# A graph layer's segment sums on one core: VectorE's steps written out, five PSUM banks, and the first layer in one place

## What was changed

VectorE's dense steps become a Python loop, so that counts and addresses are constants in the program. Each step reads its bases at fixed places behind additions (`READ_AT`), the first four of the next step included. One-hot batches are made at other places, now behind the addition of the group and no longer ahead of it. The bank of `ps_nm` becomes a fifth segment bank after its first use, with the order of banks in a table, and the vectors of the prologue go through `ps_h[0]`. The first layer of a block stands in one place behind group 14: both x parts, then both e parts. Both statistics follow addition 16.

```diff
-AT_INVERSE, AT_MEANS, AT_HIDDEN, AT_STATISTICS = (8, 9, 10), 11, (13, 14), (15, 16)
+AT_INVERSE, AT_MEANS, AT_HIDDEN, AT_STATISTICS = (8, 9, 10), 11, 14, 16
-CHUNK = 4
 BATCHES = [(0, 4), (4, 8), (8, 12), (12, 16), (16, 17)]
-MAKE_AT = {0: [(0, 2)], 4: [(0, 3), (0, 4)], 9: [(1, 0)], 13: [(1, 1)]}
-MAKE_FIRST = {0: [(0, 1)], 1: [(0, 2)], 4: [(0, 3), (0, 4)], 9: [(1, 0)], 13: [(1, 1)]}
+MAKE_FIRST = {-1: (0, 1), 0: (0, 2), 3: (0, 3), 4: (0, 4), 5: (1, 0), 12: (1, 1)}
+MAKE_AT = {0: (0, 2), 3: (0, 3), 4: (0, 4), 5: (1, 0), 12: (1, 1)}
+READ_AT = {3: (0, 4, 8), 5: (0, 8, 12), 9: (0, 12, 17), 12: (1, 0, 4)}
+BANKS = [0, 1, 2, 3, 0, 1, 4, 2, 3, 0, 1, 4, 2, 0, 1, 3, 4]
-def bank_of(j):
-    return j % 4 if j < 8 else (j - 8) % 3
-        seg = [ctx.enter_context(nc.psum_tensor(f"seg{k}", [P, 512], fp32)) for k in range(4)]
+        seg = [ctx.enter_context(nc.psum_tensor(f"seg{k}", [P, 512], fp32)) for k in range(5)]
-        ps_nm = ctx.enter_context(nc.psum_tensor("ps_nm", [P, 512], fp32))
+        ps_nm = seg[4]
...
-            def hidden(d, j):
+            def hidden(d):
+                pe.wait_ge(s_hbs, 1)
                 pe.wait_ge(s_xT, 16 * d + 16)
-                hidden_x(d, j, xT[:, :])
-                hidden_e(d, j)
+                for j in range(2):
+                    hidden_x(d, j, xT[:, :])
+                for j in range(2):
+                    hidden_e(d, j)
...
-                    if j in AT_HIDDEN:
-                        hidden(b - 1, AT_HIDDEN.index(j))
+                    if j == AT_HIDDEN:
+                        hidden(b - 1)
...
-            def step(b, dense):
-                at = bases(b, 0, CHUNK)
+            def step(b, dense, at):
+                if not dense:
+                    one_hots(b, MAKE_FIRST[-1][1])
+                later = []
                 for j in range(GPB):
-                    for ahead, batch in (MAKE_AT if dense else MAKE_FIRST).get(j, []):
-                        one_hots(b + ahead, batch)
-                    if j % CHUNK == CHUNK // 2 and len(at) < GPB:
-                        at = at + bases(b, len(at), min(len(at) + CHUNK, GPB))
                     add_group(b, j, at[j])
...
+                    make = (MAKE_AT if dense else MAKE_FIRST).get(j)
+                    if make:
+                        ahead, batch = make
+                        if not dense and (ahead, batch) == (1, 1):
+                            dve.wait_ge(s_dloc, 3)
                         one_hots(b + ahead, batch)
-                    if j in AT_INVERSE:
+                    if dense and j in AT_INVERSE:
                         block_inverse(b - 1, AT_INVERSE.index(j))
-                    if j == AT_MEANS:
+                    if dense and j == AT_MEANS:
                         block_means(b - 1)
-                    if j in AT_STATISTICS:
-                        block_statistics(b - 1, AT_STATISTICS.index(j))
+                    if dense and j == AT_STATISTICS:
+                        block_statistics(b - 1, 0)
+                        block_statistics(b - 1, 1)
...
+                    if j in READ_AT:
+                        ahead, a, z = READ_AT[j]
+                        row = bases(b + ahead, a, z)
+                        if ahead:
+                            later = row
+                        else:
+                            at = at + row
+                return later
             with dve.If(fl == 0):
-                step(0, False)
+                at = step(0, False, bases(0, 0, 4))
                 hidden_constant()
-                with dve.Fori(1, NB) as b:
-                    step(b, True)
-                at = bases(NB, 0, REST)
+                for b in range(1, NB):
+                    at = step(b, True, at)
```

More of the change, by code:

```diff
@@ L46 @@
 assert GPB * GE * NB * P <= E * P and E * NPB // N // GE == GPB
-assert MARGIN <= AT_INVERSE[0] and AT_INVERSE[-1] < AT_MEANS < AT_HIDDEN[0] and AT_HIDDEN[-1] < AT_STATISTICS[0]
+assert MARGIN <= AT_INVERSE[0] and AT_INVERSE[-1] < AT_MEANS < AT_HIDDEN < AT_STATISTICS
 assert NG == 2 * PAIRS and 0 < REST <= min(PARTS[0][1], FIRST, LEAD) and ACC_W >= N + W
-def bank_of(j):
-    return j % 4 if j < 8 else (j - 8) % 3
 def earlier_user(j):
     i = j - 1
-    while bank_of(i % GPB) != bank_of(j):
+    while BANKS[i % GPB] != BANKS[j]:
         i -= 1
@@ L567, in group @@
                     for a, z in HALVES:
-                        ins = pe.matmul(seg[bank_of(j)][a:z, 0:WM], ring_s[j][s][:, a:z], streamed,
+                        ins = pe.matmul(seg[BANKS[j]][a:z, 0:WM], ring_s[j][s][:, a:z], streamed,
                                         start=s == 0, stop=s == SLOTS - 1)
@@ L581, in transpose_vectors @@
                 pe.wait_ge(s_vec, 16 * 5)
-                pe.transpose(ps_nm[:, 0:7], vec_rows[:, :], ident[0:7, 0:7]).then_inc(s_vecT, 1)
+                pe.transpose(ps_h[0][:, 0:7], vec_rows[:, :], ident[0:7, 0:7]).then_inc(s_vecT, 1)
             def hidden_of_u():
@@ L588, in hidden_of_u @@
                 for j in range(2):
-                    ins = pe.matmul(ps_nm[:, 8 + j:9 + j], w1u[:, j * P:(j + 1) * P], vecs[0:DU, 6:7],
+                    ins = pe.matmul(ps_h[0][:, 8 + j:9 + j], w1u[:, j * P:(j + 1) * P], vecs[0:DU, 6:7],
                                     start=True, stop=True)
@@ L621, in step @@
                         pe.wait_ge(s_edge[starts[j]], 16 * b + 16)
+                    if not dense and j == BANKS.index(4):
+                        pe.wait_ge(s_dloc, 3)
                     group(b, j)
@@ L665, in _ @@
                 with pe.Fori(0, NB - 1) as d:
-                    hidden(d, 0)
-                    hidden(d, 1)
+                    hidden(d)
                 pe.wait_ge(s_final, 1)
@@ L803, in take_vectors @@
                 dve.wait_ge(s_vecT, 1)
-                dve.tensor_copy(vecs[:, :], ps_nm[:, 0:7]).then_inc(s_vecs, 1)
+                dve.tensor_copy(vecs[:, :], ps_h[0][:, 0:7]).then_inc(s_vecs, 1)
             def hidden_constant():
@@ L809, in hidden_constant @@
                 dve.wait_ge(s_hb, 1)
-                dve.tensor_tensor(hb[:, :], ps_nm[:, 8:10], vecs[:, 0:2], ALU.add).then_inc(s_hbs, 1)
+                dve.tensor_tensor(hb[:, :], ps_h[0][:, 8:10], vecs[:, 0:2], ALU.add).then_inc(s_hbs, 1)
             def centre_weights(part):
@@ L886, in add_group @@
                 window = acc[:, ds(at, W)]
-                ins = dve.tensor_tensor(window, window, seg[bank_of(j)][0:R, 0:W], ALU.add)
+                ins = dve.tensor_tensor(window, window, seg[BANKS[j]][0:R, 0:W], ALU.add)
                 ins.then_inc(s_final if final else s_acc, 1)
-            def step(b, dense):
-                at = bases(b, 0, CHUNK)
+            def step(b, dense, at):
+                if not dense:
+                    one_hots(b, MAKE_FIRST[-1][1])
+                later = []
@@ L909, in step @@
-                    if j in AT_INVERSE:
+                    add_group(b, j, at[j])
+                    if not dense and j == 2:
+                        dve.wait_ge(s_dcol_rest, 16)
+                        local_dst(GPB + FIRST, NG)
+                    make = (MAKE_AT if dense else MAKE_FIRST).get(j)
[3 more added lines that the diff above has]
+                            dve.wait_ge(s_dloc, 3)
+                        one_hots(b + ahead, batch)
@@ new lines, in step @@
+                    if not dense and j in AT_CENTRE:
+                        centre_weights(AT_CENTRE.index(j))
+                    if not dense and j == 13:
+                        take_vectors()
+                    if j in READ_AT:
[6 more added lines that the diff above has]
+                return later
```

## The program it belongs to

```python
# x: 6250 x 128, edge_attr_96: 106250 x 96, dst sorted, W1: 288 x 256, W2: 256 x 128
sums = segment_sum(edge_attr, dst, num_segments=n)
cnt = segment_sum(ones, dst, num_segments=n)
e_aggr = sums / maximum(cnt, 1.0)
h = concatenate([x, e_aggr, u[batch]], axis=1) @ W1 + b1
mu, var = mean(h, axis=0), mean((h - mu) ** 2, axis=0)
h = relu((h - mu) * rsqrt(var + 1e-5) * gamma + beta)
x = layernorm(x + h @ W2 + b2)
```

## Where the time went without the edit

| What | Value |
|---|---|
| median of 3 runs | 255.77 us (255.56 to 258.16) |
| profiled execution: its own time, its span | 257.25 us, 255.5 us |
| TensorE busy (matmuls) | 210.0 us, 82% of the span |
| VectorE busy | 152.0 us, 59% |
| ScalarE, GpSimd busy | 79.9 us (31%), 47.9 us (19%) |
| segment matmuls: idle time ahead of them | 28.1 us, 25.4 of it ended by the additions of VectorE |
| additions: idle time ahead of them | 69.9 us, 60.9 of it ended by the segment matmuls |
| mean granted TensorE clock | 0.956 of full speed |

### Its profile

One profiled execution on the slowest core, in us unless ns is written; L12 is line 12 of the kernel. 1 busy time (PEld: TensorE's weight loads), 2 busy tenths in 40 slices (PEclk: granted clock), 3 DMA queues, 4 the chain that ended last, 5 costly groups with the idle time before them and its releaser, 6 DMA issues.

```text
span 255.5 us, 10067 instructions
## 1 busy us (share of the span) xinstructions
PE 210.0 (82%) x3678; PEld 154.4 (60%) x3679; DVE 152.0 (59%) x502; ACT 79.9 (31%) x224; POOL 47.9 (19%) x51
## 2 busy tenths in 40 slices
PE   5887789798797987979879798798797968899980
PEld 1687747557476574665746648557465455399870
DVE  2776656646757467464784646726746432757783
ACT  2001313232122330322313213233032131589971
POOL 8300303003030030300302103003030040015441
PEclk9689999999999999999999999989999797999995
DMA  5999995849849588495794966838846100003333
GB/s 146 372 355 354 322 304 183 287 154 316 292 127 321 165 263 308 118 363 170 214 304 131 355 218 188 288 136 281 284 137 199 41 8 3 0 1 126 123 123 132
DMA packets 34109, 52.45 MB, mean 205 GB/s; under 512 B 1742, under 2 KB 29256, under 8 KB 34096
## 3 DMA queue, kind: packets, MB, share of 16 engines
q1 hardware_dynamic: 33222, 51.72, 61.1%
q10 hardware_dynamic: 874, 0.55, 0.8%
HBM read 49.07 MB, written 3.20 MB: 205 GB/s over the span
## 4 chain that ended last, share of the span: by engine, by line
PE 41%; DVE 21%; issue 19%; ACT 9%; DVEq 7%; DMA 2%; ACTq 0%
PE seg L568 18%; PE ps_h L601 9%; PE ps_h L596 7%; ACT cnt_rows L467 6%; DVE onehot L759 6%; PE seg L707 5%; DVE acc L887 5%; DVE meanT L863 4%; DVEq L877 3%; DMA D<-in_dst_rows 2%; ACT ring L505 1%; DVE stats L870 1%; DVEq L887 1%; DVEq L885 1%; DVEq L884 1%
## 5 line engine op out<-in xcount | busy, mean ns | idle before, releaser
L568 PE MATMUL seg<-onehot,ring 128*33 128x66 f32 (+1 forms) x3328 | 122.7, 227 | 28.1 <-DVE acc L887 25.4
L568 PEld LDWEIGHTS seg<-onehot,ring 128*33 128x33 f32 (+1 forms) x3328 | 108.5, 126 | 57.2 <-DVE acc L887 36.7
L887 DVE TENSOR_TENSOR acc<-acc,seg 97x40 f32 x208 | 39.6, 190 | 69.9 <-PE seg L568 60.9
L759 DVE TENSOR_TENSOR onehot<-ps_ft,dloc 128x640 f32<-128x640 f32 (+1 forms) x61 | 42.6, 715 | 3.4 <-issue 2.3
L406 POOL TENSOR_TENSOR x_mid<-x_blk,x_mean 128x512 f32<-128x512 f32 x12 | 12.5, 1040 | 170.8 <-ACT x_junk L449 170.8
L456 ACT ACTIVATE hT<-ps_h,hb 128x512 f32 (+1 forms) x24 | 16.5, 688 | 87.3 <-PE ps_h L601 87.3
L467 ACT ACTIVATE cnt_rows<-acc 1x512 f32 x33 | 20.7, 627 | 44.3 <-DVE acc L887 44.1
L601 PE MATMUL ps_h<-meanT,w1e 96*128 96x512 f32 x48 | 27.1, 651 | 1.1
L596 PE MATMUL ps_h<-xT,w1x 128*128 128x512 f32 x44 | 26.1, 677 | 0.0
L707 PE MATMUL seg<-w2c,ring 128*128 128x128 f32 (+1 forms) x196 | 24.1, 279 | 1.1 <-DVE ring L1002 0.7
L707 PEld LDWEIGHTS seg<-w2c,ring 128*128 128x128 f32 (+1 forms) x196 | 22.7, 191 | 2.7 <-issue 2.6
(11 more groups left out here) (99 smaller groups left out, 87.7 us busy)
## 6 DMA issues: line engine op xcount, KB each, us to landing
ring<-in_edge SPq DMA_DIRECT2D x37, 776.0 KB, 4.5
ring<-in_edge SPq DMA_DIRECT2D x12, 970.0 KB, 5.2
x_blk<-in_x SPq DMA_DIRECT2D x12, 256.0 KB, 4.5
out<-xc SPq DMA_DIRECT2D x12, 256.0 KB, 2.0
xT<-in_xt SPq DMA_DIRECT2D x11, 256.0 KB, 4.4
D<-in_dst_rows SPq DMA_DIRECT2D x1, 416.0 KB
dcols<-in_dst_cols SPq DMA_DIRECT2D x1, 374.0 KB, 7.2
xT_end<-in_xt SPq DMA_DIRECT2D x1, 309.0 KB
```

The lines of the kernel that those rows point to most:

```text
L568: ins = pe.matmul(seg[bank_of(j)][a:z, 0:WM], ring_s[j][s][:, a:z], streamed, start=s == 0, stop=s == SLOTS - 1)
L759: dve.tensor_tensor(dest, nodes, where, ALU.is_equal).then_inc(s_oh, z - a)
L887: ins = dve.tensor_tensor(window, window, seg[bank_of(j)][0:R, 0:W], ALU.add)
```

## Measured

Change in run time: -12.1%.

The changed kernel takes 225.71 us (median of 4 runs, 224.79 to 227.16) where the kernel before took 256.95 us (median of 4): a ratio of 0.8791, 95% interval 0.8715 to 0.8867.

What follows compares the result with a forecast made beforehand. TensorE bounds the steady dense blocks, busy 13.87 of 16.33 us. Shorter waits (1.28) and one restart less (0.15) save 1.4 us a block, 15 us over eleven: 255.8 - 15 = 241 us, between 232 and 251.

Steps and rivals of the forecast that it cites:

- The idle time that goes: Steady dense blocks: of 2.48 us of TensorE gaps 1.2 stay, so 1.28 us a block are saved.
- The waits left: New order of a dense block: about 0.4 us at group 5 and about 0.4 each at groups 13 and 14.
- `meanT` would be covered: First layer: both x parts (2.2 us) ahead of the first e part cover the 1.08 us of meanT.
- The busy time: Steady dense blocks: TensorE, busy 13.87 of 16.33 us, is the bound.
- one restart: First layer in one place: one restart of the group pipeline goes, about 0.15 us a block.
- Written-out steps: VectorE's dense steps: constant counts remove register steps between additions, and base reads stand behind long operations; no separate size.
- The way to the other side: VectorE's longer code: eight 16 KB packets each stop it 3 us, 24 us, about 265 us; slower by over 1%: 0.08.
- The DMA share: Steady dense blocks: the transfers' share rises from 0.73 to about 0.80, still no bound.

## Afterwards

### Why the forecast had the direction right and the size wrong

The forecast was 241 us, 232 to 251; the kernel takes 225.71 us. The main cause of the gain: VectorE hands banks back, and `meanT` over, in time for TensorE to go on, so that 15 of a block's 17 groups run in one stretch. A steady dense block went from 16.33 to 13.60 us, 2.73 less where the forecast had 1.4. In the profiled executions the ten blocks behind the first account for 29.3 of the 32.5 us by which the span fell.

No single part carries this. Undone singly in the changed kernel, four banks give 234.22 us, the first layer in two places 238.18, VectorE's loop 233.85 and the old places of one-hots and reads 240.16. A steady block is then 0.70, 1.05, 0.67 and 1.13 us longer, 3.55 together for a gain of 2.73, since the parts meet in the same waits. Alone in the kernel before, written-out steps took 10.9 us off (0.89 a steady block), and the first layer in one place only 2.8 (0.51 a steady block). (Beside these six the kernel before took 256.01 us, beside the changed kernel 256.95.) Banks or one-hot places alone were not tried.

- **The idle time that goes: about right.** The forecast took 1.28 of 2.48 us of waits out of a block. TensorE's idle time went from 2.46 us (16.33 less 13.87 busy) to 1.04 (13.60 less 12.56), so 1.42. The waits left were forecast as 0.4 us each at groups 5, 13 and 14; the trace has 0.49 and 0.50 at groups 13 and 14 and none in TensorE's matmul rows at group 5, where the weight loads waited 0.19. That `meanT` would be covered held as well.
- **The busy time: the term that failed.** The forecast took TensorE's 13.87 us busy as the bound and allowed 0.15 us for one restart. It fell by 1.31 us with the same matmuls. One group alone takes 0.68 us, and two that follow each other without a wait take 1.15 (the row below, from the kernel with VectorE's steps written out alone), so one more adds 0.47. Each stretch of groups therefore costs some 0.2 us beyond its groups, and beyond the idle time ahead of it. The kernel before had six such stretches a block, the changed one three: about 0.6 us. Waits also hide inside a stretch: with four banks again fourteen groups took 8.02 us, against 14 x 0.47 + 0.2 = 6.8, so some 1.2 us of waiting counted as busy. By the same sum some 0.7 us hid in a block of the kernel before and 0.4 in the changed one. Together the rows of segments went from 9.91 to 9.05 us, and those of the first layer from 4.39 to 3.86 with two breaks fewer. The runs with one part undone show it from the other side: from 12.56 us busy time rose again to 13.41 with four banks, 13.00 with the first layer in two places, 12.87 with VectorE's loop and 12.65 with the old places.

```profile
75.12 1.15 PE L568 MATMUL seg<-onehot,ring 128*64 128x66 f32 x32 [0.19 <-DVE acc L887]
```

- **What a page says of that.** The Trainium skill, "Perfetto Trace Analysis", section "Identifying the Most-Contended Engine", warns that TensorE's matmul busy share is a poor measure of the distance to its limit, because pipelined matmuls look smaller in the trace, and points to the busy share of weight loads, beside the arithmetic done. The trace agrees with the warning: the weight loads were busy 9.96 us of a block before and 9.81 after, while matmul busy time shrank by 1.31 us. Here, though, the matmuls looked larger than their work, since waits counted as busy.
- **Written-out steps: named in the forecast, but priced at nothing of their own.** Alone they shorten a block by 0.89 us (245.11 us, ratio 0.9568, 0.9523 to 0.9612), which is about 10 us over eleven blocks; taken out of the changed kernel they cost 0.67 a block. With the loop, the stretch of VectorE from addition 15 over both statistics to addition 0 took 2.50 us, and written out, with the same operations, 2.14; a read of the bases, 0.34 us of VectorE's queue, lay in it. Written out the read is made earlier, while VectorE is busy with the statistics. Addition 0 lets group 4 start, and the wait of 0.50 us there was gone. How much of the 0.36 us is the read and how much the register steps was not separated.
- **The way to the other side came to little.** The longer program was fetched in 5 more instruction packets, 0.04 MB, not in eight of 16 KB, and no dense block of the profiled run grew by as much as one such stop of 3 us. But two of the ten blocks took 13.95 and 13.89 us for 13.60: in each, one addition came 0.36 us later behind the block's start than elsewhere (4.58 us for 4.22, 1.19 for 0.83). With four banks, or with the first layer in two places, two blocks are longer in the same way, and one with the old places or with the steps written out alone; with VectorE's loop back in, only the first of the ten is (14.55 us, the others 14.26 to 14.30). A stop for code would fit this, but no row shows what VectorE waited for, so the cause stays open. In all it is 0.6 us, where the forecast's rival had 24. The DMA share rose from 0.73 to 0.84 in a block (forecast 0.80), and the matmuls of a steady block waited for no transfer.

### What to carry to other kernels

When TensorE waits often and briefly, its busy time is no floor: price each start of a stretch by comparing one group alone (0.68 us here) with what one more group adds where nothing waits (0.47), and look for stretches that are longer than their groups; the rows of the weight loads show some of the waits in them. Then follow the engine that frees the banks instruction by instruction: an operation ahead of a hand-over, a read of registers or a loop's bookkeeping counts in full there, and nothing where that engine waits. Parts that shorten the same waits don't add up, so one part alone and one part undone can give quite different prices (0.51 and 1.05 us of a block for the first layer here).

### What the runs showed of the hardware that was not expected

- Additions back to back are further apart written out, 0.39 us from start to start, than in the loop, where three took 0.85 us together (about 0.33 apart, the last one lasting 0.20). Writing out won in spite of this. In both programs two steps of VectorE's queue wait ahead of an addition, one for the segment and one for the addition before. Written out, the one for the addition before comes first, so both stand behind its end, and the next addition begins 0.20 us after it; in the loop the one for the segment comes first, and it is 0.13 us. That this order is the cause was not tried. VectorE's rows of the changed kernel:

```profile
111.25 0.18 DVE L887 TENSOR_TENSOR acc<-acc,seg 97x40 f32 x1
111.64 0.20 DVE L887 TENSOR_TENSOR acc<-acc,seg 97x40 f32 x1 [0.20 <-DVE acc L887]
112.03 0.20 DVE L887 TENSOR_TENSOR acc<-acc,seg 97x40 f32 x1 [0.20 <-DVE acc L887]
```

- In the kernel before, two of the ten dense blocks behind the first had a granted clock of 0.90 and took 17.60 and 17.57 us (us, busy time and instructions by engine, granted clock, DMA share, GB/s):

```profile
153.12:170.72 17.60, 15.26 (x282) 10.35 (x281) 9.96 (x29) 4.42 (x13) 2.31 (x2) 0.90 0.67 222
```

In this one, the x part and the e part of the first half took 1.92 us each, where they take 1.12 in the others, and from 166.34 to 168.18 the granted clock was 0.50, the lower of its two levels (1.2 of 2.4 GHz). The waits ahead of them, 1.15 and 0.40 us, were those of every block. The changed kernel's dense blocks kept a clock of 1.00 in the profiled run. The two slower blocks are about 2.5 us of the difference between the two profiled spans, which the forecast did not have.
